# Sums of probabilities times values gathered for two quads of heads in one PSUM bank

### Which function is being tuned?

```python
q = sh(xn @ Wq.T + bq); k = sh(xn @ Wk.T + bk); v = sh(xn @ Wv.T + bv)
scores = jnp.einsum('bhqd,bhkd->bhqk', q, k)
rel = jnp.einsum('bhqd,ld->bhql', q + u[None, :, None, :], r)
scores = (scores + _rel_shift(rel, S, S)) * HEAD_DIM ** (-0.5)
scores = jnp.where(mask[None, None], NEG, scores)
p = jax.nn.softmax(scores, axis=-1)
ctx = jnp.einsum('bhqk,bhkd->bhqd', p, v).transpose(0, 2, 1, 3).reshape(B, S, D_MODEL)
return ctx @ Wo.T + bo
```

### What was edited?

Two quads of a step, 2r and 2r+1, now share one filling of the bank. Each of the four row groups takes 18 rows: head g of the first quad (8 channels and denominator) and head g of the second. The weights of each matmul are 18 columns wide: for the first quad its 9 value columns and 9 zeros, for the second 9 zeros and its 9 columns. So each matmul writes all 18 rows and adds nothing to the other quad's. Copy, transposes, reciprocal and product run once for two quads. The zeros stand once in the middle of `values`, between the two heads' columns. The heads of the value projection, its bias and the output projection are permuted on the host to fit. All entries of `SOONER` for the order of the stages are set anew.

```diff
+V_HEADS = np.arange(NH).reshape(NQ // 2, 2, G).transpose(0, 2, 1).reshape(NH)
+V_ORDER = (V_HEADS[:, None] * DH + np.arange(DH)).reshape(D)
...
-SOONER = {("pe", "max"): 3681, ("pe", "context"): -3403, ("pe", "d"): 3405, ("act", "score"): -6013,
-          ("act", "copy"): -3078, ("act", "d"): 14095, ("act", "gelu"): -6749, ("dve", "a"): 5491,
-          ("dve", "d"): 2737, ("dve", "top"): 1057, ("pe", "top"): -291, ("dve", "context"): -734,
-          ("pe", "a"): 449, ("act", "high"): 796}
+SOONER = {("act", "a"): 2050, ("act", "copy"): -2947, ("act", "d"): 3470, ("act", "gelu"): -6121,
+          ("act", "high"): -4560, ("act", "score"): -6013, ("act", "up"): -283, ("dve", "a"): 5491,
+          ("dve", "context"): 4512, ("dve", "d"): 3685, ("dve", "low"): -4239, ("dve", "max"): 2389,
+          ("dve", "top"): -10687, ("dve", "x"): 3798, ("pe", "a"): 449, ("pe", "context"): -6619,
+          ("pe", "d"): 13988, ("pe", "down"): -3069, ("pe", "max"): 5079, ("pe", "top"): 2598,
+          ("pe", "up"): -3037}
...
-        values = sb("values", [P, 2, QT, NH, V_COLS])
+        values = sb("values", [P, 2, QT, NH // 2, 3, V_COLS])
...
         def pe_pv(pe, k, s, u):
-            q, w = k * NQ + s, UNIT_NO[k, s, u]
+            r, j, w = (k * NQ + s) // 2, s % 2, UNIT_NO[k, s, u]
...
-                if q >= len(bank_pv):
-                    pe.wait_ge(pv_read, q - len(bank_pv) + 1)
+                if j == 0 and r >= len(bank_pv):
+                    pe.wait_ge(pv_read, r - len(bank_pv) + 1)
...
-                    last = nc.tensor.matmul(bank_pv[q % len(bank_pv)][32 * g:32 * g + V_COLS, first + lo:first + hi],
-                                            values[:, par, x, s * G + g, :], probs[:, w % RING, g, lo:hi],
-                                            start=u == 0 and lo == 0, stop=u == n_units(k) - 1 and hi == n)
+                    last = nc.tensor.matmul(bank_pv[r % len(bank_pv)][32 * g:32 * g + 2 * V_COLS, first + lo:first + hi],
+                                            values[:, par, x, s // 2 * G + g, j:j + 2, :].rearrange("p j c -> p (j c)"),
+                                            probs[:, w % RING, g, lo:hi], start=j == u == 0 and lo == 0,
+                                            stop=j == 1 and u == n_units(k) - 1 and hi == n)
...
-            nc.scalar.activation(context_raw[:, q % 2, 0:width], bank_pv[q % len(bank_pv)][:, 0:width], ACT.Copy)\
+            nc.scalar.activation(context_raw[:, r % 2, 0:width], bank_pv[r % len(bank_pv)][:, 0:width], ACT.Copy)\
...
-                last = nc.tensor.transpose(out[:, i * P:(i + 1) * P], context_raw[:, q % 2, i * P:(i + 1) * P],
+                last = nc.tensor.transpose(out[:, i * P:(i + 1) * P], context_raw[:, r % 2, i * P:(i + 1) * P],
...
-            nc.vector.reciprocal(rden[:, 0:n, :], got[:, :, :, DH]).then_inc(rden_done, 1)
-            dve.wait_ge(rden_done, q + 1)
-            nc.vector.tensor_tensor(context[:, k % 2, 0:n, s * G:(s + 1) * G, :], got[:, :, :, 0:DH],
-                                    rden[:, 0:n, :].unsqueeze(3).broadcast_to((P, n, G, DH)), ALU.mult)\
+            nc.vector.reciprocal(rden[:, 0:n, :, :], got[:, :, :, :, DH]).then_inc(rden_done, 1)
+            dve.wait_ge(rden_done, r + 1)
+            dst = context[:, k % 2, 0:n, s // 2 * 2 * G:(s // 2 + 1) * 2 * G, :].rearrange("p t (g j) d -> p t g j d", j=2)
+            nc.vector.tensor_tensor(dst, got[:, :, :, :, 0:DH], rden[:, 0:n, :, :].unsqueeze(4)
+                                    .broadcast_to((P, n, G, 2, DH)), ALU.mult).then_inc(dve_took, 1)
```

More of the change, by code:

```diff
@@ L175, in block_tiles, with last_pair @@
     return list(range(t0, t0 + n))
+def last_pair(k):
+    return (k + 1) * NQ // 2 - 1
 def own_slot(k):
@@ L402, in quad_stages, with pair_stages @@
             w and ("pe", ("sums", *UNITS[w - 1])), u == 0 and ("act", ("a", a, "v")),
[L403 to L406, removed]
+            u == 0 and q > 1 and s % 2 == 0 and ("act", ("copy", q // 2 - 1)), shape="columns")
+    if s % 2:
+        pair_stages(add, full, q // 2)
+def pair_stages(add, full, r):
+    (k, s), before = QUADS[2 * r + 1], r - 1
+    n = n_tiles(k)
+    add("act", ("copy", r), 170 + 0.83 * n * P, ("pe", ("sums", k, s, n_units(k) - 1)), r and ("act", ("copy", before)),
+        r >= 2 and ("pe", ("context", r - 2)))
+    full(("context", r), n * 200, "dve", ("act", ("copy", r)), r and ("pe", ("context", before)),
          k >= 2 and ("pe", ("d", k - 2, "context")))
-    add("dve", ("context", q), 320 + 58 * n, q and ("dve", ("context", q - 1)))
+    add("dve", ("context", r), 330 + 110 * n, r and ("dve", ("context", before)))
 def d_stages(add, full, k):
@@ L414, in d_stages @@
     in_turn, short = k and ("pe", ("d", before, "down")), d_short(k)
-    full(("d", k, "context"), n * 224, "act", ("dve", ("context", k * NQ + NQ - 1)), in_turn)
+    full(("d", k, "context"), n * 224, "act", ("dve", ("context", last_pair(k))), in_turn)
     add("act", ("d", k, "context"), 260 + 0.84 * width, ("sp", ("wd", l)))
@@ L635, in build @@
         context = sb("context", [P, 2, 4, NH, DH])
-        rden = sb("rden", [P, 4, G])
+        rden = sb("rden", [P, 4, G, 2])
         top = sb("top", [P, 2, G * 4])
@@ L708, in build @@
         N_WA, N_WD, N_MASK, N_TABLE, N_LATE, N_STACKS = (16 * n for n in (2, 5, 3, 8, 9, 4))
-        INIT = 3 + len(bank_pv) + E
+        INIT = 4 + len(bank_pv) + E
         def of_half(half, n):
@@ L1020, in a_act @@
             else:
-                nc.scalar.activation(values[:, par, tiles[0]:tiles[0] + len(tiles), :, 0:DH],
-                                     got[:, 0:width].rearrange("p (t h d) -> p t h d", t=len(tiles), d=DH),
+                dst = values[:, par, tiles[0]:tiles[0] + len(tiles), :, :, :].rearrange("p t h j c -> p (t h) j c")
+                nc.scalar.activation(dst[:, :, 0:3:2, 0:DH],
+                                     got[:, 0:width].rearrange("p (a j d) -> p a j d", j=2, d=DH),
                                      ACT.Copy).then_inc(act_took, 1)
@@ L1087, in pe_d @@
             if name == "context":
-                wait_taken(pe, "context", k * NQ + NQ - 1)
+                wait_taken(pe, "context", last_pair(k))
                 for i in range(n):
@@ L1345, in pe_pv, with act_context @@
             last.then_inc(pv_done, 1)
-        def act_context(act, q):
-            k, s = QUADS[q]
+        def act_context(act, r):
+            k, s = QUADS[2 * r + 1]
             width = n_tiles(k) * P
             act.wait_ge(pv_done, UNIT_NO[k, s, n_units(k) - 1] + 1)
-            if q >= 2:
-                wait_product(act, "context", q - 2)
-            nc.scalar.activation(context_raw[:, q % 2, 0:width], bank_pv[q % len(bank_pv)][:, 0:width], ACT.Copy)\
+            if r >= 2:
+                wait_product(act, "context", r - 2)
+            nc.scalar.activation(context_raw[:, r % 2, 0:width], bank_pv[r % len(bank_pv)][:, 0:width], ACT.Copy)\
@@ L1355, in act_context, with pe_context @@
               .then_inc(pv_read, 1)
[L1357 to L1361, removed]
+        def pe_context(pe, r):
+            k, s = QUADS[2 * r + 1]
+            pe.wait_ge(pv_read, r + 1)
+            free_bank(pe, "context", r)
+            out = bank_of("context", r)
             for i in range(n_tiles(k)):
-                last = nc.tensor.transpose(out[:, i * P:(i + 1) * P], context_raw[:, q % 2, i * P:(i + 1) * P],
+                last = nc.tensor.transpose(out[:, i * P:(i + 1) * P], context_raw[:, r % 2, i * P:(i + 1) * P],
@@ L1364, in pe_context, with dve_context @@
                                            ident[:, :])
             last.then_inc(dve_ready, 1)
-        def dve_context(dve, q):
-            k, s = QUADS[q]
+        def dve_context(dve, r):
+            k, s = QUADS[2 * r + 1]
             n = n_tiles(k)
[L1371 to L1374, removed]
-            nc.vector.reciprocal(rden[:, 0:n, :], got[:, :, :, DH]).then_inc(rden_done, 1)
-            dve.wait_ge(rden_done, q + 1)
-            nc.vector.tensor_tensor(context[:, k % 2, 0:n, s * G:(s + 1) * G, :], got[:, :, :, 0:DH],
-                                    rden[:, 0:n, :].unsqueeze(3).broadcast_to((P, n, G, DH)), ALU.mult)\
-              .then_inc(dve_took, 1)
+            wait_product(dve, "context", r)
+            if r:
+                wait_taken(dve, "context", r - 1)
+            got = bank_of("context", r)[:, 0:n * P].rearrange("p (t g c) -> p t g c", t=n, g=G)[:, :, :, 0:2 * V_COLS]
+            got = got.rearrange("p t g (j c) -> p t g j c", j=2)
+            nc.vector.reciprocal(rden[:, 0:n, :, :], got[:, :, :, :, DH]).then_inc(rden_done, 1)
[3 more added lines that the diff above has]
+                                    .broadcast_to((P, n, G, 2, DH)), ALU.mult).then_inc(dve_took, 1)
@@ L1659, in _ @@
             act.wait_ge(init_done, 1)
-            nc.scalar.activation(squares[:, 0:1], values[:, 0, 0, 0, DH:V_COLS], ACT.Exp).then_inc(preloaded, 1)
```

(11 more changed lines are left out.)

### Where does the old version spend its time?

How to read it: one execution, slowest core, us unless ns; L and a number is a source line. 1 busy time by engine, 2 the same in 40 slices (tenths; PEclk the granted TensorE clock), 3 DMA queues, 4 the chain that set the end, 5 groups by cost and what they waited for, 6 DMA issues and landing times.

```text
span 629.5 us, 15678 instructions; the slowest of 8 cores (619.1 to 629.5 us)
## 1 busy us (share of the span) xinstructions
PE 520.9 (83%) x5864; PEld 272.9 (43%) x5864; DVE 461.4 (73%) x1237; ACT 426.3 (68%) x599; POOL 185.0 (29%) x429
## 2 busy tenths in 40 slices
PE   1366887999899898998989999798897668898887
PEld 1132443443344444443344444243544334455787
DVE  5665998788878787878969979698694448963432
ACT  1223776667878786777878788586687636688764
POOL 0222535035323444505504346115044500020000
PEclk9765999898989899999989999798998968998989
DMA  8496013000702211301240411301000222000000
GB/s 172 123 222 196 4 32 100 15 15 22 185 2 54 76 48 49 97 1 35 95 94 3 128 45 52 81 3 35 1 3 2 71 59 65 3 2 2 2 5 5
DMA packets 33087, 34.70 MB, mean 55 GB/s; under 512 B 8125, under 2 KB 27366, under 8 KB 32598
## 3 DMA queue, kind: packets, MB, share of 16 engines
q1 hardware_dynamic: 33014, 33.71, 20.0%
HBM read 23.20 MB, written 10.29 MB: 53 GB/s over the span
## 4 chain that ended last, share of the span: by engine, by line
PE 51%; DVE 17%; DMA 9%; ACT 8%; issue 7%; POOL 3%; SPq 3%; DVEq 0%; ACTq 0%; POOLq 0%
PE bank_pv L1342 13%; DVE top L1237 10%; PE dve_bank L1205 9%; PE act_pair L1293 7%; DMA q_stack<-neg_top 6%; PE dve_bank L1106 4%; PE act_pair L1111 4%; ACT probs L1317 3%; PE dve_bank L1483 2%; PE act_pair L1477 2%; PE dve_bank L1212 2%; DMA va<-in_va 1%; ACT inner L1133 1%; DMA rot<-in_rot 1%; PE act_pair L966 1%
## 5 line engine op out<-in xcount | busy, mean ns | idle before, releaser
L1237 DVE TENSOR_REDUCE top<-dve_bank 128x1 f32<-128x512 f32 (+2 forms) x496 | 292.7, 634 | 58.7 <-PE dve_bank L1212 31.3
L1317 ACT ACTIVATE probs<-act_pair,powers 128x1024 f32<-128x1024 f32 (+2 forms) x288 | 268.1, 971 | 74.8 <-PE act_pair L1293 65.0
L1342 PE MATMUL bank_pv<-probs,values 128*9 128x256 f32 (+2 forms) x2304 | 153.7, 359 | 1.9 <-POOL probs L1323 0.8
L1323 POOL TENSOR_SCALAR_AFFINE_SELECT probs<-probs 128x512 f32<-128x512 f32 x96 | 60.4, 638 | 195.7 <-ACT probs L1317 195.6
L1205 PE MATMUL dve_bank<-k_first,q_stack 56*128 56x512 f16 (+3 forms) x416 | 74.9, 372 | 34.9 <-DVE top L1237 16.4
L1293 PE MATMUL act_pair<-q_stack,k_first 58*128 58x256 f16 (+3 forms) x704 | 71.7, 280 | 19.1 <-DMA q_stack<-neg_top 15.4
L1342 PEld LDWEIGHTS bank_pv<-probs,values 128*9 128x9 f32 x2304 | 43.3, 90 | 52.2 <-issue 27.7
L1205 PEld LDWEIGHTS dve_bank<-k_first,q_stack 56*128 56x128 f16 x416 | 21.7, 95 | 91.5 <-DVE top L1237 48.1
L1293 PEld LDWEIGHTS act_pair<-q_stack,k_first 58*128 58x128 f16 x704 | 25.5, 96 | 56.3 <-DMA q_stack<-neg_top 21.1
L1212 PE MATMUL dve_bank<-ident,mask_b 64*128 64x64 bf16 (+1 forms) x576 | 37.9, 207 | 0.0
L1127 ACT ACTIVATE inner<-act_pair,vd 128x256 f32<-128x256 f32 (+2 forms) x44 | 22.2, 513 | 19.1 <-PE act_pair L1111 19.1
(11 more groups left out here) (161 smaller groups left out, 725.0 us busy)
## 6 DMA issues: line engine op xcount, KB each, us to landing
we<-in_we SPq DMA_DIRECT2D x9, 512.0 KB, 4.2
q_scratch<-split_q SPq DMA_DIRECT2D x11, 256.0 KB, 2.5
q_stack<-q_scratch SPq DMA_DIRECT2D x12, 224.0 KB
k_scratch<-split_k SPq DMA_DIRECT2D x8, 256.0 KB, 3.2
w<-in_wd SPq DMA_DIRECT2D x8, 256.0 KB, 5.0
k_scratch<-split_k SPq DMA_DIRECT2D x16, 128.0 KB, 2.0
q_stack<-q_scratch SPq DMA_DIRECT2D x4, 448.0 KB
k_first<-k_scratch SPq DMA_DIRECT2D x6, 256.0 KB
```

Of the source, the lines that this page charges most:

```text
L1237: nc.vector.reduce_max(dst[:, half * HM + heads[0]:half * HM + heads[0] + len(heads), qt], bank_of("max", q, i)[:, 0:len(heads) * n].rearr ...
L1317: nc.scalar.activation(dst, src, ACT.Exp, scale=powers[:, layer_of(k) % 2, 4:5]).then_inc(act_took, 1)
L1323: nc.gpsimd.affine_select(out=tile, in_=tile, compare_op=ALU.is_ge, fill=0.0, base=0, pattern=[[0, G], [1, P]], channel_multiplier=-1).the ...
L1342: last = nc.tensor.matmul(bank_pv[q % len(bank_pv)][32 * g:32 * g + V_COLS, first + lo:first + hi], values[:, par, x, s * G + g, :], probs ...
```

### What were the times without the change?

| | before |
|---|---|
| time, median of 3 runs | 634.73 us (630.56 to 637.65) |
| time of the profiled execution | 631.2 us |
| its span (slowest core, core 5) | 629.5 us (cores: 619.1 to 629.5) |
| granted TensorE clock of that core, mean | 0.92 of full speed |
| PE busy | 520.9 us, 83% |
| DVE busy | 461.4 us, 73% |
| ACT busy | 426.3 us, 68% |
| POOL busy | 185.0 us, 29% |

### What was predicted before the run?

The prediction took TensorE as nearest to its limit, busy 269.6 of 300 us from 180 to 480 us. It summed 634.7 - 9 (transposes) - 2 (copies and divisions) to about 624 us, range 611 to 636 us.

### Faster or slower?

The kernel now needs 3.1% less time.

| | before | after |
|---|---|---|
| time, median of 4 runs | 634.37 us (630.56 to 637.65) | 614.33 us (611.5 to 616.84) |
| ratio to before | | 0.969 (95%: 0.962 to 0.977) |
| time of the profiled execution | 631.2 us | 614.9 us |
| its span, slowest core | 629.5 us | 613.1 us |
| PE busy, that core | 520.9 us | 507.1 us |

The kernel became 20.0 us faster. Beside later experiments the changed kernel ran once more and took 617.1 us, 0.973 of the kernel before (0.966 to 0.981).

What follows compares the result with a forecast made beforehand.

Steps and rivals of the forecast that it cites:

- faster by over 1%: The forecast's outcome for the whole kernel against the one before, given a chance of 0.65.
- Half the transposes, 14.2 us of TensorE: On TensorE, 52 of the 104 transposes go, at 273 ns each, taking away 14.2 us.
- Of that, 9 us last: With TensorE busy some nine tenths of the middle, 9 of the 14.2 us of transposes shorten the kernel's time.
- Copies and divisions give perhaps 2 us: ScalarE loses 9.2 us of copies, VectorE at most 7 us; having slack, they give perhaps 2 us through TensorE's shorter waits.
- shorter waits for banks: TensorE's waits for a free bank of sums fall by half; through them copies and divisions give perhaps 2 us.
- The new urgencies move the time either way, zero in the sum: The new urgencies reorder everything and can move the time by several us either way; the sum has no term for them.
- Wider weight loads cost 4 ns each, the strongest way to a slower kernel: In the sums' matmuls, 9 more columns cost about 4 ns a load, 9 us over 2304 loads; slower by over 1%: 0.12.
- the later, joint contexts: In the slower case, the new order exposes these for another 10 us, making the time about 643 us with the loads.

### Why was the prediction right, and where it was too small?

The forecast was 624 us, with a range of 611 to 636 us, and faster by over 1% as the likeliest case. Measured were 614.33 us against 634.37, a ratio of 0.969 (0.962 to 0.977): the right side and inside the range, but with 20.0 us gained where 10.7 were forecast.

**Main cause.** TensorE, over 80% busy, lost 52 transposes, and the order was fitted to the new set of stages, so that the freed time did not turn into idle time. Over eight cores its busy time fell by 14.4 us and its idle time by 2.7 us, together the 17.1 us of the traced spans. With all removed copies, transposes and divisions put back in the new order, the kernel took 0.990 of the kernel before instead of 0.969 to 0.973: 10 to 13 of the 20 us came back with this work, though the doubled transposes cost TensorE only 5.8 of the 10.4 us that had gone. With the joint bank but the old table it took 0.993. There TensorE's busy time had fallen just as well, from 517.0 to 505.1 us, but its idle time had grown from 107.7 to 114.7 us (105.0 with the new table): without the fitted order most of the gain is not there. With no table at all in either kernel the joint bank took 639.2 us and the old banks 647.5, 8.2 us apart, at the same idle time.

**Half the transposes, 14.2 us of TensorE: right mechanism, size too large.** The forecast multiplied 52 by 273 ns. Transposes of one group overlap, and the busy time of the group fell from 20.2 to 9.8 us, by 10.4. Issuing the 52 that remain twice, next to each other, added only 5.6 us of busy time.

**Of that, 9 us last: perhaps about right, by luck.** The forecast took two thirds of a number that was too high. In the pair without a table TensorE's busy time differed by 8.6 us and the time by 8.2, nearly one for one. The doubled transposes fit this (5.6 us more of TensorE, 0.7 to 1.1% or 4 to 7 us more of time) but cannot show it, as the intervals of their ratio and of the changed kernel's overlap. One for one, the 10.4 us removed would be about 10: two misses that cancel. With the old table, though, 11.9 us less of busy time gave a mean span only 4.8 us shorter, so no fixed share of it lasts in every order.

**Copies and divisions give perhaps 2 us: not settled.** The copies' own 9.2 us and VectorE's 6.4 us were sized well. What they were worth is open. By the ratios, the step from the transposes doubled to all work put back (22 more copies, and VectorE's 44 instructions cut into 88 of half the size) was 1.0%, about 6 us, but with the intervals of both anything from about 1 to 11 us fits. By the traces, layers 0 to 2 got 2.4 us longer in that step, on the cores at a granted clock of 0.92 to 0.93. Of the shorter waits for banks that the forecast counted on, one is seen: on core 3 TensorE's idle time before the transposes fell from 3.1 to 0.7 us. The matmuls of sums there waited 0.3 us for a free bank before and 0.4 after, so nothing was to be had from them. The matmuls of the score maxima waited longer for VectorE than before (22.1 and 22.4 us in the two traces, 19.4 before, means of eight cores), and ScalarE's waits for matmuls of sums stayed nearly the same (16.6 us, then 15.3 and 16.1).

**The new urgencies move the time either way, zero in the sum: this step failed.** They are no gain by themselves: the kernel before took 1.4% longer with the new table. But the table does not act alone. For the joint bank the new one is worth 1.9 to 2.3%, 12 to 15 us, against the old one, and the forecast had no such term. Its sum of 624 us lies near the 626.8 us of the joint bank with the old table. A table fitted anew to the old banks was not tried, so it is not shown how much of the 12 to 15 us comes from fitting it to the joint bank and how much from a longer search. One place where the orders differ is seen in the trace: with the old table the feed-forward of a core's first own tile, with two table loads of ScalarE of 1.28 us, stood among the exponentials of the last quad, and it took 15.0 us from the last maxima to the last sums; with the new table it took 9.2 us. Which entries of the table give what was not tried.

**Wider weight loads cost 4 ns each, the strongest way to a slower kernel: it did not come.** They cost more than interpolated, 98 ns instead of 90 (means of eight cores), but the matmuls of sums stayed at 151.2 us of busy time, from 151.3, so the loads hid behind other matmuls. Nor did the later, joint contexts cost the 10 us of that case: the attention of the own tiles took 56.6 us, from 56.0. The Trainium skill, "TensorE: Matmul & The Clock Gate", section "LDWEIGHTS (loading the stationary operand)", gives the time of a load as the number of columns divided by 1.2, in ns; by that estimate 9 more columns are 7.5 ns, and the traces, at 8 ns more, agree better with it than with the interpolation. For the whole load they do not agree: 18 columns would be 15 ns, and the measurement, 98 ns, decides.

**What is left of the 20 us.** The experts' stage, which the change leaves alone, was 4.5 us shorter in the traces, 54.5 to 50.0. About the same 330 matmuls took 45.7 us at a granted clock of 0.88 on core 0 before, and 39.6 us at 1.00 after. On the two slowest cores, which set the time, the stage took 53.3 and 52.6 us, so little of it is in the 20 us. Since only one execution of the kernel before was traced, whether the change causes this is open. With the removed work put back in the same order the stage took 51.3 us, and with other tables 51.9 to 52.4 us.

### What carries over to other kernels?

Price removed matmuls by the fall of their group's busy time, not by count times duration: neighbours overlap, and here 14.2 us by count were 10.4. In a kernel whose order comes from a list scheduler with fitted weights, change the stages and fit again before judging the change: here the same structural change was worth 0.7% with the old weights and 3% with its own, and busy and idle time of the fullest engine, taken apart, show which of the two is at work. When idle time before one group of an engine falls, look whether it has grown before another: here ScalarE's waits for matmuls of sums fell by 8 us before the copies, but by only 0.5 to 1.3 us in all. And do not price a small term by the difference of two ratios that each carry half a per cent: 2 us and 6 us could not be told apart that way.

### What did the runs show of the hardware that was not expected?

A second transpose right behind the first added far less than its recorded 273 ns: 52 more made 5.6 us of busy time, 108 ns each. With two banks of heads side by side in 18 weight columns, a load took 98 ns instead of 90 (means of eight cores), and the busy time of the matmuls behind it stayed (151.3 and 151.2 us). A table load of ScalarE took 1.28 us, and the next instruction followed at once (the load started at 560.84 us, the instruction at 562.13). The experts' stage, with nearly the same instructions (332 and 330 matmuls), took 56.6 us on core 0 of one kernel at a mean granted clock of 0.88 (between the levels of 1.2 and 2.4 GHz) and 49.7 us on core 0 of the other at 1.00; a comparison of single cores would have seen 6.9 us of gain where the change removed nothing.
